# First stage of a four-block kernel: filter tables made in single operations spread over the groups of keys, and value results in two pairs of PSUM banks

### What does this kernel compute?

```python
# block 0                                   # block 2
K = x_vision @ Wk                           k = y @ wk + bk
V = x_vision @ Wv                           v = y @ wv + bv
# filter of block 0, n = 64 states of each of 128 channels d, 1024 positions
dt = exp(log_dt); dtA = dt[:, None] * (A_re + 1j * A_im)
dC = (C_re + 1j * C_im) * (exp(dtA) - 1.0) / A
K = 2.0 * einsum('dn,dnl->dl', dC, exp(dtA[:, :, None] * arange(L))).real
```

### What does the change do?

The rates (two of the four rows of coefficients) are copied and transposed ahead of the rest, after group 0; the other two follow after group 8. The series for the exponential moves from before the groups to after group 5 on VectorE. The table operations, which stood in three blocks on VectorE (after groups 1, 3 and 7) and two on ScalarE (after groups 2 and 5), stand one or two at a time after the groups that `DVE_AT`, `ACT_AT` and `POOL_AT` name. The second phase table has its own buffer. Values go to banks 7 and 0 or 1 and 2 in turn, so TensorE waits for the evacuation of two groups back. Block 0's values are kept in four slots in place of the whole.

```diff
-        V0 = sb(b1, "V0", [P, NG, D])
+        VSLOTS = 4
+        V0 = sb(b1, "V0", [P, VSLOTS, 4, D])
...
-        zb, ua, ub = table("zb"), table("ua"), table("ub")
+        zb, ua, ub, phaseA = table("zb"), table("ua"), table("ub"), table("phaseA")
...
-        S4_AT = {"coefficients": 0, "rows": 0, "phases": 1, "b_rates": 1, "b_trig": 2, "b_table": 3,
-                 "a_rates": 4, "a_trig": 5, "a_table": 7}
+        DVE_AT = {"rates": 0, "b_turns": 1, "b_phases": 2, "a_turns": 3, "a_phases": 4, "roots": 5, "b_table": 6,
+                  "coefficients": 7, "a_real": 9, "a_imag": 10, "a_sum": 11, "a_table": 12}
+        ACT_AT = {"b_mag": 2, "b_abs": 3, "b_trig": 4, "a_abs": 5, "a_first": 6, "a_second": 7, "a_mag": 9}
+        POOL_AT = {"b_mag": 0, "a_mag": 7}
+        PE_AT = {"rates": 0, "coefficients": 8}
+        def v_banks(i):
+            return (7, 0) if i % 2 == 0 else (1, 2)
...
-                    sp.dma_start(v0_rows[:, 4 * j:4 * j + wj // P, :], V0[:, 4 * j:4 * j + wj // P, :])\
-                        .then_inc(S("v0_out"), 16)
+                    sp.dma_start(v0_rows[:, 4 * j:4 * j + wj // P, :], V0[:, j % VSLOTS, 0:wj // P, :])\
+                        .then_inc(S(f"v0_out{j % VSLOTS}"), 16)
...
-                    if i == S4_AT["b_rates"]:
+                    if i == POOL_AT["b_mag"]:
                         s4_magnitudes(rowsT[:, 0, :])
-                    if i == S4_AT["a_rates"]:
+                    if i == POOL_AT["a_mag"]:
...
+                def s4_mag(count):
+                    act.wait_ge(S("mag_ready"), count)
+                    C.activation(table_(mag), table_(mag), ACT.Exp).then_inc(S("mag_exp"), 1)
+                def s4_b_abs():
+                    act.wait_ge(S("phase_ready"), 1)
+                    C.activation(table_(work), table_(phase), ACT.Abs).then_inc(S("abs_done"), 1)
                 def s4_b_trig():
-                    act.wait_ge(S("mag_ready"), 1)
-                    C.activation(table_(mag), table_(mag), ACT.Exp).then_inc(S("mag_exp"), 1)
-                    act.wait_ge(S("phase_ready"), 1)
-                    achain(C.activation(table_(work), table_(phase), ACT.Abs))
                     act.wait_ge(S("quarter_ready"), 1)
-                    trig(zb, lo, False)
-                    trig(zb, hi, True)
+                    act.wait_ge(S("abs_done"), 1)
+                    trig(zb, lo, False, phase)
+                    trig(zb, hi, True, phase)
+                def s4_a_abs():
+                    act.wait_ge(S("phase_ready"), 2)
                     act.wait_ge(S("trig_done"), 2)
-                    act.sem_inc(S("zb_trig"), 1)
-                def s4_a_trig():
-                    act.wait_ge(S("phase_ready"), 2)
-                    achain(C.activation(table_(work), table_(phase), ACT.Abs))
-                    for dst, cos_rows, sin_rows in ((ua, lo, hi), (ub, hi, lo)):
-                        trig(dst, cos_rows, False)
-                        trig(dst, sin_rows, True)
-                    act.wait_ge(S("trig_done"), 6)
-                    act.sem_inc(S("ua_trig"), 1)
-                    act.wait_ge(S("mag_ready"), 2)
-                    C.activation(table_(mag), table_(mag), ACT.Exp).then_inc(S("mag_exp"), 1)
+                    C.activation(table_(work), table_(phaseA), ACT.Abs).then_inc(S("abs_done"), 1)
+                def s4_a_trig(dst, cos_rows, sin_rows):
+                    act.wait_ge(S("abs_done"), 2)
+                    trig(dst, cos_rows, False, phaseA)
+                    trig(dst, sin_rows, True, phaseA)
...
-                    C.copy(V0[:, 4 * i:4 * i + w // P, :],
-                           ps[:, 7, 0:w].rearrange("p (c k) -> p c k", k=P)).then_inc(S("v0_evac"), 1)
-                    if i == S4_AT["b_trig"]:
+                    if i >= VSLOTS:
+                        act.wait_ge(S(f"v0_out{i % VSLOTS}"), 16 * (i // VSLOTS))
+                    C.copy(V0[:, i % VSLOTS, 0:w // P, :],
+                           ps[:, v_banks(i)[0], 0:w].rearrange("p (c k) -> p c k", k=P)).then_inc(S("v0_evac"), 1)
+                    if i == ACT_AT["b_mag"]:
+                        s4_mag(1)
+                    if i == ACT_AT["b_abs"]:
+                        s4_b_abs()
+                    if i == ACT_AT["b_trig"]:
                         s4_b_trig()
-                    if i == S4_AT["a_trig"]:
-                        s4_a_trig()
+                    if i == ACT_AT["a_abs"]:
+                        s4_a_abs()
+                    if i == ACT_AT["a_first"]:
+                        s4_a_trig(ua, lo, hi)
+                    if i == ACT_AT["a_second"]:
+                        s4_a_trig(ub, hi, lo)
+                    if i == ACT_AT["a_mag"]:
+                        s4_mag(2)
...
+                    dve.wait_ge(S("tau_ready"), 1)
+                    for half in (slice(0, NS), slice(NS, 2 * NS)):
+                        V.tensor_copy(rows[:, 0, half], a(rr)).then_inc(S("rate_rows"), 1)
+                        V.tensor_copy(rows[:, 1, half], a(tau)).then_inc(S("rate_rows"), 1)
+                def s4_roots():
...
-                    dve.wait_ge(S("rowsT_ps"), 1)
-                    dchain(V.tensor_copy(rowsT[:, :, :], ps[:, 3, :].rearrange("p (a d) -> p a d", d=D)))
+                def s4_rate_tables():
+                    dve.wait_ge(S("rates_ps"), 1)
+                    dchain(V.tensor_copy(rowsT[:, 0:2, :], ps[:, 3, 0:2 * D].rearrange("p (a d) -> p a d", d=D)))
...
+                def s4_a_real():
+                    dve.wait_ge(S("rowsT_ps"), 1)
+                    dchain(V.tensor_copy(rowsT[:, 2:4, :], ps[:, 3, 2 * D:4 * D].rearrange("p (a d) -> p a d", d=D)))
+                    dve.wait_ge(S("trig_done"), 4)
+                    tt(table_(ua), table_(ua), over_d(rowsT[:, 2, :]), ALU.mult)
+                def s4_a_imag():
+                    dve.wait_ge(S("trig_done"), 6)
+                    tt(table_(ub), table_(ub), over_d(rowsT[:, 3, :]), ALU.mult)
+                def s4_a_sum():
+                    tt(table_(ua), table_(ua), table_(ub), ALU.add)
...
+                                               ps[:, v_banks(i)[1], c * P:(c + 1) * P].rearrange("p (q h v) -> p q h v", h=4, v=DH1),
                                                bv1[:, :].rearrange("p (q h v) -> p q h v", h=4, v=DH1), ALU.add)
                     last.then_inc(S("v1_evac"), 1)
-                    if i == S4_AT["coefficients"]:
+                    if i == DVE_AT["rates"]:
+                        s4_rate_tables()
+                    if i == DVE_AT["b_turns"]:
+                        turns(phase, rowsT[:, 1, :])
+                    if i == DVE_AT["b_phases"]:
+                        phases(phase, work)
+                    if i == DVE_AT["a_turns"]:
+                        turns(phaseA, a(turnsA))
+                    if i == DVE_AT["a_phases"]:
+                        phases(phaseA, ub)
+                    if i == DVE_AT["roots"]:
+                        s4_roots()
+                    if i == DVE_AT["b_table"]:
+                        s4_b_table()
+                    if i == DVE_AT["coefficients"]:
                         s4_coefficients()
-                    if i == S4_AT["phases"]:
-                        s4_phases()
-                    if i == S4_AT["b_table"]:
-                        s4_b_table()
-                    if i == S4_AT["a_table"]:
+                    if i == DVE_AT["a_real"]:
+                        s4_a_real()
+                    if i == DVE_AT["a_imag"]:
+                        s4_a_imag()
+                    if i == DVE_AT["a_sum"]:
+                        s4_a_sum()
...
-                    if i >= 1:
-                        pe.wait_ge(S("v0_evac"), i)
-                        pe.wait_ge(S("v1_evac"), i)
+                    if i == 0:
+                        pe.wait_ge(S("q0"), 1)
+                    if i >= 2:
+                        pe.wait_ge(S("v0_evac"), i - 1)
+                        pe.wait_ge(S("v1_evac"), i - 1)
                     for c in range(w // P):
-                        for bank, cols in ((7, slice(0, P)), (0, slice(P, 2 * P))):
+                        for bank, cols in zip(v_banks(i), (slice(0, P), slice(P, 2 * P))):
                             last = M.matmul(ps[:, bank, c * P:(c + 1) * P], ctxT[:, r, c * P:(c + 1) * P],
                                             wv[:, cols], start=True, stop=True)
                     last.then_inc(S("v_ps"), 1)
-                    if i == S4_AT["rows"]:
-                        pe.wait_ge(S("q0"), 1)
+                    if i == PE_AT["rates"]:
+                        pe.wait_ge(S("rate_rows"), 4)
+                        for k in range(2):
+                            last = M.transpose(ps[:, 3, k * D:(k + 1) * D], rows[:, k, :], ident[:, :])
+                        last.then_inc(S("rates_ps"), 1)
+                    if i == PE_AT["coefficients"]:
+                        pe.wait_ge(S("rates_ready"), 1)
```

(46 more changed lines are left out.)

### Where does the old version spend its time?

The page is one execution under the profiler, slowest core; times in us unless marked ns, Lnnn a source line. Parts: engine busy times, 40 slices in busy tenths (PEclk is TensorE's granted clock), DMA queues, the critical chain, the costliest instruction groups (busy, mean ns, idle before and its releaser), DMA issues. The chain is left out here.

```text
span 1931.3 us, 22669 instructions
## 1 busy us (share of the span) xinstructions
PE 1597.6 (83%) x8253; PEld 609.9 (32%) x8253; DVE 867.1 (45%) x2332; ACT 1382.8 (72%) x1382; POOL 180.1 (9%) x156
## 2 busy tenths in 40 slices
PE   4357878889898898367669999999999999995997
PEld 3236424455455455343321111111111111113342
DVE  5734599999999999746340000000000000003323
ACT  3462578788788788421229999999999999992432
POOL 2745011111111111000000000000000000000000
PEclk8557899999999999578669999999999999997998
DMA  2233066977977977844000000400220000003000
GB/s 73 66 98 101 11 125 133 221 168 159 222 164 158 224 159 175 205 102 122 4 17 1 1 1 13 60 1 1 34 39 1 1 1 1 1 1 94 0 0 11
DMA packets 69263, 143.53 MB, mean 74 GB/s; under 512 B 21738, under 2 KB 40643, under 8 KB 68219
## 3 DMA queue, kind: packets, MB, share of 16 engines
q0 software_dynamic: 13616, 75.73, 19.6%
q1 hardware_dynamic: 55098, 65.43, 12.9%
q10 hardware_dynamic: 432, 0.85, 0.1%
HBM read 52.78 MB, written 13.99 MB: 35 GB/s over the span
## 5 line engine op out<-in xcount | busy, mean ns | idle before, releaser
L1867 ACT ACTIVATE ex<-ps 128x1536 f32<-128x1536 f32 x536 | 721.9, 1493 | 5.4 <-PE ps L1821 5.3
L1836 PE MATMUL ps<-ex,V 128*9 128x512 f32 x3200 | 419.2, 596 | 0.5 <-ACT ex L1867 0.4
L796 PE MATMUL ps<-K,qst 128*128 128x512 f32 (+1 forms) x832 | 391.3, 601 | 34.2 <-ACT srow L866 21.3
L1821 PE MATMUL ps<-Q,K 52*128 52x512 bf16 (+1 forms) x1632 | 322.4, 385 | 39.2 <-ACT ex L1867 34.2
L1877 DVE COPY o<-ps 9x512 f32<-9x512 f32 x32 | 22.0, 687 | 713.6 <-PE ps L1840 712.9
L997 DVE MAX8 cand<-srow 128x8 f32<-128x200 f32 (+1 forms) x1024 | 319.2, 360 | 9.5 <-ACT srow L866 9.5
L957 DVE SCALAR_TENSOR_TENSOR both<-srow,top,both 128x1536 f32<-128x1536 f32 (+1 forms) x128 | 239.4, 1870 | 19.9 <-ACT both L883 19.6
L866 ACT COPY srow<-ps 128x1024 f32<-128x1024 f32 (+1 forms) x224 | 205.2, 924 | 43.6 <-PE ps L796 43.1
L883 ACT ACTIVATE both<-srow,shift 128x1536 f32<-128x1536 f32 (+1 forms) x128 | 209.5, 1638 | 22.3 <-DMA both<-both 20.9
L796 PEld LDWEIGHTS ps<-K,qst 128*128 128x128 f32 x832 | 150.5, 198 | 170.5 <-issue 116.9
L1821 PEld LDWEIGHTS ps<-Q,K 52*128 52x128 bf16 (+1 forms) x1632 | 60.5, 93 | 447.9 <-ACT ex L1867 433.4
(11 more groups left out here) (326 smaller groups left out, 1139.3 us busy)
## 6 DMA issues: line engine op xcount, KB each, us to landing
both<-both POOLq DMA_DIRECT2D x69, 768.0 KB, 8.8
v_ring<-v_rows SPq DMA_DIRECT2D x84, 256.0 KB, 4.9
both<-both POOLq DMA_DIRECT2D x23, 898.0 KB, 13.2
K<-k_parts SPq DMA_DIRECT2D x48, 204.0 KB
k_parts<-kl SPq DMA_DIRECT2D x12, 384.0 KB, 2.6
V<-v_rows SPq DMA_DIRECT2D x4, 900.0 KB, 7.6
v_rows<-v1g SPq DMA_DIRECT2D x12, 288.0 KB, 3.9
srow<-v_rows SPq DMA_DIRECT2D x1, 3200.0 KB, 17.6
```

The costliest lines, as they stand in the source:

```text
L796: last = M.matmul(ps[:, BANK_OF[item] + b, 0:c1 - c0], qst[:, h, :], K0[:, c0:c1], start=True, stop=True)
L1821: last = M.matmul(out, K1[rows_, quad % 2, hh // 2, keys], Q1[rows_, 4 * quad + hh, tb * TB:(tb + 1) * TB], start=True, stop=True, tile_po ...
L1836: last = M.matmul(out, V1[:, quad % 2, g, VW * j:VW * j + VW], ex1[:, slot(w, 4 * g + j), :], start=g == 0, stop=False, tile_position=(0, ...
L1867: C.activation(ex1[:, s:s + NBANK, :], ps[:, b:b + NBANK, :], ACT.Exp)\
```

### How fast was the old version?

| | before |
|---|---|
| median of 3 runs | 1939.58 us (1935.05 to 1943.68) |
| profiled execution: its own time, its span | 1933.22 us, 1931.3 us |
| busy share of the span: PE, DVE, ACT, POOL | 83%, 45%, 72%, 9% |
| first matmul of a tap | at 178.49 us |
| first matmul of the second stage | at 203.02 us |
| mean granted TensorE clock | 0.902 |

### Faster or slower?

The kernel now needs 1.5% less time.

| | before | after |
|---|---|---|
| median, runs | 1937.32 us, 4 runs (1934.21 to 1943.68) | 1911.24 us, 4 runs (1901.66 to 1915.41) |
| ratio to before | | 0.9849, 95% interval 0.9827 to 0.987 |
| profiled execution: its own time, its span | 1933.22, 1931.3 us | 1901.66, 1899.9 us |
| first matmul of a tap | 178.49 us | 145.11 us |
| first matmul of the second stage | 203.02 us | 169.64 us |

By the ratio the kernel is faster by about 29 us, with 25 to 33.5 us as its interval; the two medians of the table are 26.1 us apart. In the two traces the groups of keys end 33.4 us sooner (178.49 - 145.11); the taps themselves take 18.65 us in both. The later stages show no gain; their length is 1728.3 us in one trace and 1730.3 in the other. So the gain lies where the change was made.

The account below looks back on a forecast made before the run. No engine was taken to bound the first stage; engines take turns around blocks of filter work. The busiest engine's 86 us plus 26 us uncovered waits make 112 us for 158, so 1939.6 becomes 1893 us, range 1879 to 1910.

Parts of the forecast that it names:

- no engine bounds the stage: First stage, about 20 us to the first tap at 178.4 us: in 158.4 us the busiest engine, VectorE, is busy 85.95.
- filter work in blocks stops the groups: First stage: TensorE stands still for whole blocks of coefficients, table and trigonometry work; four such waits total 48.0 us.
- spreading it takes most of each block off the path: Groups: one or two table operations a group, with TensorE one group ahead, cover most of each block; gain 46 us.
- the second pair of banks: Value banks in the groups: lets TensorE run one group ahead, so most of each block is covered; no separate size given.
- TensorE's four long waits (48.0 us): Groups: 10.72 us for coefficients, 11.07 and 11.46 behind VectorE's tables, 14.76 behind ScalarE's trigonometry, all claimed on the path.
- The sum: Groups before the first tap: 86 us busy plus 26 us uncovered make 112 us for 158, a gain of 46.
- the busiest engine's 86 us: Groups: the busiest engine still needs 86 us for the same work after the change.
- 26 us of uncovered waits: Groups: waits left on top of the 86 us, an estimate of about half of the four waits' 48 us.
- VectorE and GpSimd exclude each other: Table operations: GpSimd's product took 11.08 us beside VectorE's and 7.03 alone; spread work will go on colliding.
- The exposed end: End of the groups: the last table product now stands behind the last group, just ahead of the taps; no size given.

### Why the direction was right and the size too large

**What bounded the stage: right.** The forecast said that no engine bounds the stage, that filter work in blocks stops the groups, and that spreading it takes most of each block off the path. Spreading is the main cause of the gain. Two kernels, both with two pairs of banks and both with all coefficients made by group 0, differ by it (and by the four slots for values): tables in blocks start the taps at 179.6 us, with a ratio of 0.9998 to the kernel before, spread ones at 148.2 us, with 0.985. The difference is 31.5 us, where the whole change brought the taps forward by 33.4 us (178.5 to 145.1 us). TensorE's clock, which the forecast did not mention, may carry a part: for the same 307 matrix products TensorE was busy 76.6 us with tables in blocks, at a granted clock of 0.67, and 67.8 us with spread ones, at 0.76. How much of that lies on the path was not tested. Transposing the rates early, ahead of the other coefficients, moved the taps by another 3.0 us, which is within what two traces of one program differ by (up to 3.5 us).

**What the banks do: wrong.** The forecast let the second pair of banks share the credit, since TensorE can run one group ahead, and it took every one of TensorE's four long waits (48.0 us) to lie on the path. With tables in blocks the pair moved the time by nothing (ratio 0.9998, 0.9986 to 1.001), though it took two of the four away, 22.5 us for VectorE's evacuations. In their place TensorE's waits for ScalarE grew from 25.0 to 40.1 us, and those that hang on context loads from 20.4 to 32.0 us. With spread tables, taking the pair away cost 4.7 us at the first tap, not much above the 3.5 us that traces of one program differ by. The ring passes through ScalarE and the sync queue too, and running ahead of one engine only reaches the next one's block.

**The sum: the step that failed.** The forecast took the busiest engine's 86 us as unchanged and put 26 us of uncovered waits on it: 112 us of groups, a gain of 46 us, 1893 us. Measured were 125.1 us of groups: VectorE busy 95.8 us, and 29.3 us idle. The busy term was mis-sized by 9.8 us and the uncovered one by 3.3. The busy term grew for two reasons. The series of 128x64 operations, which had run ahead of the groups (11.3 to 16.4 us in the kernel before), now lies among them, about 5 us. And instructions that wait for the other engine count as busy. The forecast saw VectorE and GpSimd exclude each other and gave that no term of its own. With GpSimd's splits cut from 512 to 4 columns the groups took 115.0 us and VectorE was busy 87.9 us. So the splits cost 10.1 us here, by their own work and by the turns together, where 13.1 us were missing. The traces show two ways for it: the splits lengthen VectorE's tables, and, themselves held until a table ends, they come late for the store of the keys, the context load behind it, and ScalarE's next keys. How the 10.1 us divide between these and the splits' own work was not taken apart. GpSimd's three operations take 2.9 us in a group alone, but each can wait some 4 us for a table.

**Even so it is no sum of an engine and a rest.** With all coefficients made and transposed after group 0, and the tables spread, VectorE was busy only 77.2 us up to the taps, 18.6 less, and yet these came no sooner but 3.0 us later. Removing the most visible collision (a 128x64 operation of 7.08 us behind GpSimd's table, and a 9.3 us wait of TensorE behind it) by starting GpSimd's second magnitude table one group later brought 1.0 us. Putting each context load ahead of one group's stores, but still behind those of the group before, brought 2.5 us. All three differences at the taps are within the spread of single traces. In each of these traces the freed wait was followed by another in the ring TensorE, ScalarE, VectorE, GpSimd, sync queue.

**The exposed end: seen, not sized.** The forecast said that the last table product would stand just ahead of the taps. TensorE waits 9.5 us there, where it waited 1.2 us before. VectorE is busy for 9.1 of these 9.5 us, so they are no part of its 29.3 us of idle time: they are the end of its busy term, which nothing covers.

**The whole time.** 1911.2 us was measured, where 1893 was forecast with 1879 to 1910 as the range, so just above its top; the gain was 29 us by the ratio (26 us by the medians) in place of 46. The stage gave 33.4 us in the traces. The later stages took 1728.3 us in the trace of before and 1730.3 in that of after; in the traces of five variants of this change they took 1733 to 1735 us, and in that of the kernel before with two pairs of banks alone 1732 us. Whether the earlier start changes something there, or this is the spread of single executions, was not tested.

### What carries over to other kernels?

Where work stands in blocks in the queues of a ring of engines, try spreading it one operation per turn, even when no engine is busy more than 55% of the time (86 of 158.4 us here); here it was worth 31.5 us, and extra buffers between two engines were worth nothing before it. Ask what the engines will share: VectorE's table operations and GpSimd's took turns here like one queue, while evacuations from PSUM and a maximum over one operand did not. Price a wait by taking it away: with GpSimd's table moved one group on, TensorE's wait behind the collision fell from 9.3 to 5.6 us and the taps came 1.0 us sooner, since the ring had another wait ready. And read a second trace of the same program before believing 3 us.

### What did the runs show of the hardware?

A VectorE operation on 128x64 float32 took 0.23 us free and 7.08 us when it started 0.04 us behind a GpSimd table of 7.03 us: it sat the table out just as an operation of 4096 columns did (9.25 us for 4.41). When VectorE had tables one behind the other, GpSimd got one instruction in between: at 43.5 to 51.3 us in the kernel after, its subtraction and its cast each sat through one VectorE table instruction (3.08 and 4.69 us for 1.15 and 0.61). Evacuations from PSUM with one SBUF operand kept their 0.88 us for four beside a GpSimd table, and a maximum over 512 columns of one SBUF operand kept its 0.69 us.

```profile
42.36 3.22 DVE L470 TENSOR_SCALAR work<-phase 128x4096 f32<-128x4096 f32 x1
43.50 3.08 POOL L362 TENSOR_TENSOR res<-k1f,kl 128x512 f32<-128x512 f32 x1
45.61 5.26 DVE L483 TENSOR_TENSOR phase<-phase,work 128x4096 f32<-128x4096 f32 x1
46.65 4.69 POOL L363 CAST kl<-res 128x512 bf16<-128x512 f32 x1
```

These are lines of the timeline of the kernel after. Each time the engine that started first ran, the other's record covers its wait, and then they changed places.
